# Transposes of the identity placed in four waits of TensorE in a decoder layer with routed experts

**Profile.** One profiled execution on the slowest core, in us unless ns is written; L12 is line 12 of the kernel. 1 busy time (PEld: TensorE's weight loads), 2 busy tenths in 40 slices (PEclk: granted clock), 3 DMA queues, 4 the chain that ended last, 5 costly groups with the idle time before them and its releaser, 6 DMA issues.

```text
span 301.5 us, 7152 instructions
## 1 busy us (share of the span) xinstructions
PE 249.1 (83%) x2687; PEld 173.8 (58%) x2687; DVE 182.1 (60%) x472; ACT 124.3 (41%) x263; POOL 128.3 (43%) x184
## 2 busy tenths in 40 slices
PE   4799998958999989887989629999999999960840
PEld 4555477837788777766545515666666656630620
DVE  1599458656687799793678401445544677750790
ACT  2412259674655774763845012333333333300041
POOL 8900003571000104717867600455555555552790
PEclk9999999995899999999999956999999999995885
DMA  7999995600000000375522234344444443103951
GB/s 217 335 342 348 351 216 105 204 1 2 2 4 2 2 5 3 107 235 182 181 72 107 105 90 123 92 143 140 141 135 123 137 132 103 55 4 113 350 181 52
DMA packets 37407, 39.52 MB, mean 131 GB/s; under 512 B 5075, under 2 KB 35199, under 8 KB 37376
## 3 DMA queue, kind: packets, MB, share of 16 engines
q1 hardware_dynamic: 33536, 30.66, 35.5%
q0 software_dynamic: 3840, 8.43, 8.0%
HBM read 27.49 MB, written 13.68 MB: 137 GB/s over the span
## 4 chain that ended last, share of the span: by engine, by line
PE 51%; DVE 23%; ACT 6%; DMA 6%; issue 5%; POOL 4%; SPq 3%; POOLq 0%; DVEq 0%
PE psum L771 15%; PE psum L789 6%; PE psum L753 5%; DVE region_w L1001 4%; PE psum L524 4%; DVE negmax L997 4%; PE psum L667 3%; POOL sorted_rows L1380 3%; SPq L400 3%; PE psum L572 2%; DMA region_q<-in_ctx_dram 2%; PE psum L781 2%; PE psum L649 2%; PE psum L685 2%; PE psum L654 2%
## 5 line engine op out<-in xcount | busy, mean ns | idle before, releaser
L1409 POOL DMA_INDIRECT routed_rows<-region_w,dest x48 | 47.5, 989 | 53.8 <-DVE region_w L1100 46.5
L771 PE MATMUL psum<-big,region_o 128*64 x192 | 48.3, 396 | 0.0
L1088 DVE TENSOR_TENSOR region_w<-psum,region_w 128x256 f32<-128x256 f32 x24 | 10.2, 425 | 46.4 <-ACT region_w L1280 46.4
L1275 ACT ACTIVATE region_o<-psum,nw 128x256 f32<-128x256 f32 x48 | 20.2, 471 | 40.8 <-PE psum L753 40.8
L1380 POOL DMA_INDIRECT sorted_rows<-region_v,row_i x32 | 31.8, 993 | 9.8 <-issue 7.8
L771 PEld LDWEIGHTS psum<-big,region_o 128*64 128x64 f32 x192 | 25.0, 140 | 15.4 <-issue 5.5
L773 PE MATMUL psum<-big,region_o 128*64 128x256 f32 x128 | 32.8, 401 | 0.0
L1145 ACT ACTIVATE region_w<-psum 128x512 f32<-128x512 f32 x35 | 19.5, 596 | 22.9 <-PE psum L685 20.0
L789 PE MATMUL psum<-big,region_o 128*64 x96 | 24.9, 382 | 1.0 <-DVE region_o L1091 1.0
L997 DVE TENSOR_REDUCE negmax<-psum 128x16 f32<-128x1024 f32 x16 | 19.5, 1217 | 10.2 <-PE psum L667 10.2
L753 PE MATMUL psum<-ident,region_q 128*128 128x128 f32 x96 | 17.1, 305 | 8.4 <-DMA region_q<-sorted_rows 8.4
(11 more groups left out here) (208 smaller groups left out, 587.0 us busy)
## 6 DMA issues: line engine op xcount, KB each, us to landing
big<-in_L_ffn_w_dram SPq DMA_DIRECT2D x3, 2560.0 KB, 20.1
region_q<-sorted_rows SPq DMA_DIRECT2D x64, 64.5 KB
big<-routed_rows SPq DMA_DIRECT2D x8, 512.0 KB, 7.2
big<-in_L_ffn_w_dram SPq DMA_DIRECT2D x3, 768.0 KB, 8.1
sorted_rows<-fill SPq DMA_DIRECT2D x1, 2064.0 KB, 25.4
region_q<-sorted_rows SPq DMA_DIRECT2D x16, 129.0 KB
big<-in_L_ffn_w_dram SPq DMA_DIRECT2D x3, 512.0 KB, 6.1
res<-in_x_dram SPq DMA_DIRECT2D x2, 512.0 KB, 4.7
```

What stands on the lines that cost most here:

```text
L771: mm(gu[0:HT, n * GU:(n + 1) * GU], xT_b[:, c, n * P:n * P + HT], big[:, c * GU:][:, bass.ds(at[n], GU)], start=(c == 0), stop=(c == KC - ...
L1409: g.indirect_dma_start(routed_rows[:, :], bass.IndirectOffsetOnAxis(ap=dest[:, slot, n:n + 1], axis=0), y_e[slot][:, n, :], None, bounds_c ...
```

**Starting point.**

- median of 3 runs: 303.03 us (302.79 to 303.57)
- the profiled execution: 303.91 us, span 301.5 us
- mean granted TensorE clock: 0.928
- PE (TensorE matmul) busy: 249.1 us, 83%
- DVE (VectorE) busy: 182.1 us, 60%
- POOL (GpSimd) busy: 128.3 us, 43%
- ACT (ScalarE) busy: 124.3 us, 41%
- chain that ended last: PE 51%, DVE 23%, ACT 6%, DMA 6%, issue 5%, POOL 4%

**Task.**

```python
def reference(x, ctx, pos, ...):
    q, k, v = x @ Wq.T, x @ Wk.T, x @ Wv.T
    kvt = cumsum(k * v, axis=-2) * sqrt(256) / 64
    x = layernorm(x + (q * kvt) @ Wo.T)
    q = rope(x @ xWq, pos)                     # 32 heads of 8
    k, v = split(ctx @ Wkv); k = rope(k, pos)
    w = softmax(q @ k.T / sqrt(8))             # per sequence and head
    x = layernorm(x + (w @ v) @ Wout + bout)
    h = rmsnorm(x) * norm_w
    topk_w, ids = top_k(softmax(h @ router_w.T), 4)
    topk_w = topk_w / sum(topk_w)
    routed = sum over the 4 experts e of topk_w[e] * (silu(h @ w1_gate[e]) * (h @ w1_up[e])) @ w2[e]
    shared = (silu(h @ sg) * (h @ su)) @ sd
    return layernorm(x + routed + shared)
```

**Change tried.** A helper `keep_busy` writes a number of transposes of the identity to a bank. The loop over the query tiles calls it with 5 behind each tile, and the loop over steps with 18 behind the first scores. Each call has a group of its own in the list of groups; the first four name no bank, the fifth names bank 4. These groups have no reader, and `acquire` does not wait for a group of this kind. Two plain loops add 50 transposes into bank 7 ahead of the first expert block and 60 into bank 2 behind the last.

```diff
@@ -291,6 +291,7 @@
         for i in range(PR):
             group(("qT", i), "A")
+            group(("busy", i), None)
@@ -312,6 +313,8 @@
         for s in range(STEPS):
             if s < B:
                 group(("S", s), "V", 0, RT)
+            if s == 0:
+                group(("busy", PR), None, 4)
             if s > PV_LAG and s % 2 == 1:
@@ -373,7 +376,8 @@
         def acquire(pe, key):
             for earlier in dict.fromkeys(PREV[key]):
-                pe.wait_ge(*READ[earlier])
+                if earlier[0] != "busy":
+                    pe.wait_ge(*READ[earlier])
@@ -572,6 +576,11 @@
+            def keep_busy(i, n):
+                acquire(pe, ("busy", i))
+                for k in range(n):
+                    ins = tr(ps(("busy", i))[:, 0:P], ident[:, :], ident[:, :])
+                complete(ins, ("busy", i))
             for i in range(PR):
                 pe.wait_ge(qrot_ready, i + 1)
                 acquire(pe, ("qT", i))
@@ -580,6 +589,7 @@
                 complete(ins, ("qT", i))
+                keep_busy(i, 5)
@@ -668,6 +678,8 @@
                     complete(ins, ("S", s))
+                if s == 0:
+                    keep_busy(PR, 18)
                 if s >= PV_LAG:
                     values(s - PV_LAG)
@@ -796,6 +808,8 @@
             for key in (("tables", 0), ("u", 3), ("sd", 3)):
                 pe.wait_ge(*READ[key])
+            for n in range(50):
+                tr(bank[7][:, 0:P], ident[:, :], ident[:, :])
             w = {0: find_weights(0)}
             transposed_in(0), transposed_in(1)
             gate_up(0, w[0])
@@ -809,6 +823,8 @@
                 down(b, w[b])
 
+            for n in range(60):
+                tr(bank[2][:, 0:P], ident[:, :], ident[:, :])
             for t in range(TT):
                 pe.wait_ge(ld_y[t], 16)
```

**Outcome.** The edit cost 1.9% of the run time.

The changed kernel takes 309.46 us (median of 4 runs, 308.18 to 310.8) against 303.3 us before; the ratio is 1.0187, 95% interval 1.0141 to 1.0232: slower by 1.4 to 2.3%. The mean granted clock of the profiled execution rose from 0.928 to 0.960, while its span grew from 301.5 to 307.1 us. Runs of the kernel before spread from 301.4 to 308.2 us, the longer the lower their clock, so single runs two microseconds apart say little. The traces have to carry the argument, and there is one trace for each kernel: where the clock fell is what happened in that run.

A forecast was written before the change was run, and what follows sets the result against it. Where the change acts, TensorE was taken as mostly waiting, its clock falling to half and staying there after work returns. +2.7 - 1.4 - 2.3 and 0 at the end gave -1.0 us, 302.0 us, range 300.0 to 304.9.

The forecast's parts named there:

- a new wait of the first scores: At the first scores: they wait until ScalarE has read the fourth query tile in bank 1, 67.7 us instead of 65.02, +2.7 us.
- clock kept in the first steps: Steps 0 to 2 run some 2.1 us longer at half clock; counted -1.4 us, as new idle time may lower the clock.
- clock kept at the expert start: 6 us of expert work at half clock could become 3, gaining 0.5 to 3.2 us; counted -2.3 for the gap left.
- 0 at the end: The 60 transposes stop about 2.5 us before the first gathered rows; clock probably fallen, so 2.18 us to first sum stay.
- 2.2 us of full clock in a gap of 2.6 us: Behind the first scores: 18 transposes at about 0.12 us each fit the gap before scores of step 1 at full clock.
- the strongest way to a slower time: Clock falls while first scores wait; 18 transposes take over 4 us against a 2.6 us gap, giving 304.9 us.
- busy nearly throughout from 178.9 us on: Expert stage: TensorE was taken as busy nearly throughout from 178.9 us, with half clock lasting to about 186.3 us.

**Why the prediction was wrong.**

The prediction was 302.0 us, slightly faster, as a sum of +2.7 us (a new wait of the first scores), -1.4 us (clock kept in the first steps), -2.3 us (clock kept at the expert start) and 0 at the end. The kernel took 309.46 us against 303.3. Its profiled run is 5.6 us longer than that of the kernel before: 1.8 us up to the last scores, 2.1 us from there to the last send of sorted rows, 1.7 us behind it. The new wait was forecast rightly. The step that failed is the gain at the expert start, counted as -2.3 us and measured as nothing; and the router's stage and the transfers behind it, which the sum left out without a reason, cost 2.1 and 1.1 us more, the end another 0.6.

**What made it slower: the four new groups moved the query tiles' banks, and the many added transposes cost time of their own.** With the banks moved and no transpose added the kernel took 307.32 us (ratio to before 1.0103, interval 1.0043 to 1.0163); with all transposes but the old banks it took 307.25 us (1.0115, 1.0044 to 1.0187). So either alone costs about 1%, and both together 1.9%.

**The banks.** Banks go by the number of groups so far, so a group behind each query tile put the fourth tile into bank 1, which the first scores overwrite. They then wait until ScalarE has copied all four tiles: they start at 67.96 us instead of 65.02, released by ScalarE's copies. With all transposes but the old banks the last scores started at 127.42 us, 3.2 us ahead of the change's 130.64. The prediction had this term, read from the code and from the end of ScalarE's copies at 67.7 us, and its size (+2.7 against +2.94) was right.

**The 18 transposes did not fit.** The prediction put them at 2.2 us of full clock in a gap of 2.6 us, and named the clock falling during the new wait as the strongest way to a slower time. That happened: the scores ran at half clock (1.24 us), the transposes took 3.15 us, and the scores of step 1 came 0.9 us later still. With the old banks the same 18 took 2.18 us and the scores of step 1 waited for VectorE, not for them. The clock that came back for step 2 returned 2.06 us, more than the 1.4 us counted, so the whole early part is +1.8 us where the sum had +1.3.

**The expert start gained nothing: the step with the largest miss inside the sum.** The prediction counted -2.3 us between bounds of 0.5 and 3.2. After the change the second and third transposes of the experts lie 4.66 us apart, before 4.65. The 50 transposes ended at 181.0 us, the first two row loads left gaps of 1.91 and 1.45 us, and the clock fell at 183.8 us, just ahead of the work that was to profit. The Trainium skill, in "TensorE: Matmul & The Clock Gate", section "HAM oscillation — how this bites in real kernels", tells of a kernel in which waits for transfers between bursts of products bring the low clock back each time. The trace agrees in that the clock fell behind two such waits. The gain itself is real: in one run of a kernel with fewer, larger products, where the gaps were 1.14 and 1.45 us and the clock held, the two transposes lie 2.47 us apart. In four traces with a first gap of 1.91 to 2.44 us the clock fell each time. The prediction had seen the gap and discounted too little for it; it also took TensorE as busy nearly throughout from 178.9 us on, where the trace before has it idle for 0.90 us up to 180.11, waiting for the second rows. And the first rows came later than before, 7.62 us behind the last send instead of 6.63; an estimate from these rows is that with the old 6.63 us the first gap would have been 0.9 us.

**The router lost 2.1 us that the sum had no term for.** From the last scores to the last send the change takes 44.70 us against 42.60. TensorE stood for 1.27 us between two transposes of one tile with nothing visible to wait for, and the clock was at half from 146.2 to 149.6 us. A kernel that reached the router at the same moment (130.74 against 130.64 us) with 8 larger products instead of the 38 early transposes had neither, and sent its last rows 2.0 us earlier. The three kernels with 38 early transposes (the change, the change with the old banks, and the latter without the two late groups) all had the wait at this same transpose (1.27, 1.70 and 1.59 us); those without them did not. What makes it is not settled. Adding 38 very small products, which the profile records as 76 parts, gave only 0.43 us, a few instructions earlier, and no loss that could be measured, so more instructions alone are not enough. In the traces of the three a transfer of 16 KB on the instruction queue comes 1 us or so ahead of the wait; but the other kernels have one at much the same place too (the kernel before at 139.2 us) with no such wait behind it. The Trainium skill, in "Runtime: NRT & Kernel Launch", section "Instruction fetch mechanics", says that a long program is streamed in blocks of 16 KiB and that the cost of crossing from one to the next is mostly hidden. The size agrees with the trace (23 packets, 0.38 MB); whether this wait is such a crossing that was not hidden no run here shows. Nor does the wait have to come first: with only the two late groups of transposes added there was a half-clock spell of the router from 141.5 us on without any wait. That kernel had reached the last scores at 127.36 us; one with few, larger products reached them at 126.80 us and had no spell, so an early arrival alone does not explain it either.

**Later transfers and the end added 1.7 us more, without a term.** From the last send to the first load of sorted rows the change takes 3.6 us against 2.6 us before. In the traces this goes together with a transfer on the instruction queue between 170 and 178 us: six kernels that had one took 3.3 to 4.1 us, four that had none 2.6 to 2.8 us. It was not isolated. At the end the 60 transposes did what the prediction doubted, since the first sums ran at full clock (1.13 us a tile, first sum out 1.24 us after its rows instead of 2.18 us); but the third tile's rows came a microsecond late, the clock then fell at 289.6 us, and the stage ended 0.6 us behind before.

The idea itself was worth some 2 us: with the query tiles' banks as before and the same four places filled by a few larger products instead of 148 transposes, the kernel took 301.9 us, ratio to before 0.9929 (0.9881 to 0.9977). The form in which it was put in lost more than that. How much of the loss with the old banks belongs to the wait, how much to the moment at which the clock falls, stays open, as runs of one kernel differ by several microseconds.

**What to carry to other kernels.**

Where buffers are dealt out by a running count, adding an entry moves all that follow: work out the new neighbours of each buffer before the cost of the added work, since a reader that is in nobody's way may now be in front of the critical chain. Filling a wait to hold the clock pays only if the clock is still held when the real work comes: look at what gap is left behind the fill (here it fell with 1.91 us and held with 1.14 us), and size the fill for the low clock too, as 18 transposes that took 2.18 us at full clock took 3.15 us where the clock had fallen. Few large instructions did better here than many small ones (301.9 against 307.25 us with the same banks), so try both, and look for waits that no semaphore explains after lengthening a program.

**What was not expected of the hardware.**

- A product of the identity with 512 columns in float32 took 0.86 us at full clock, in two recorded parts; with 256 columns it took 0.43 us.
- TensorE stood for 1.27 to 1.70 us inside a run of four transposes with no releaser in the profile, at the same transpose in the three kernels with 38 added transposes ahead of it.
- The mean granted clock and the time went apart: 0.960 in the slower kernel against 0.928 in the faster. Among runs of one kernel they went together: the kernel before took 301.4 us at a mean clock of 0.950 and 305 us at 0.93.
